# A fused attention and expert kernel: queries' lower halves first, smaller first loads, and the first router inside the score loop

## The edit

The four lower steps now come first and the four upper ones after them, with a new order of issue. The operands of the first pair are loaded ahead of those of the other pairs, in transfers of 32 rows and 96 rows instead of 128. A step's maxima are placed by one DMA instead of two. Projection, residual, normalisation and router of the first 512 tokens (D, W, N, X, R, C) lie inside the last two strings of ISSUE and take buffers of the score ring. One filler matmul goes before each score group ahead of the first B.

```diff
 ISSUE = (
-    "AAAAAAAAAATAAAA",
-    "BABABAABAPABAPTABAPAPAA",
-    "BABABAPABHBAABPBABAABPTBAABPBAABPABA",
-    "BAPBPTBAPABABHBA",
-    "BAABPBAABPBAPPABTPABAPABHBAPBAABPBABABAA",
-    "BPBAPTBAABPBAABP",
-    "BAABPBTAABPBPABHBAPBAABPBAABPBAABPAB",
-    "BPBTHBPBPBPBP",
-    "BBPBHBPBPPBBPBHBPBPBDPBBPWBPPPXRG")
-DD_AT, WO_AT, X_AT, ROUTER_AT, GATE_AT = 1, 2, 4, 4, 4
-RES_D, NORM_AT, GATE_D = 1, 2, 4
-SCALE_AFTER = ((), (), (0,), (1,), (2,), (3,), (4,), ())
+    "AAAAAAAAATAAAA",
+    "BABABABABTBAAAPA",
+    "BAABPTBAABABPABPA",
+    "BHBAPTBAAPBAPABPABAPA",
+    "BAPABPABHBTPAABPABPA",
+    "BHBAPBAPABABHBAPBAABPBAABPABPTBAABPBAA",
+    "BPBAPBAPABABAPBAABPBAABABPBTABHABPBAA",
+    "BPABPBAABPABAPBABAPBAABPBHBTBDBPB",
+    "BPBPBPBPPBWBPBNPBHBPBPBXBBPBRCPPPH")
+DD_AT, WO_AT, X_AT, ROUTER_AT = 3, 3, 4, 4
+COPY_AT, COPYX_AT, GATE_AT = 2, 4, 4
+SCALE_D, RES_D, NORM_AT, GATE_D = 1, 2, 3, 4
-BUSY_START = 14
+BUSY_START = 18
+BUSY_EARLY = 1
-STEPS = [(pair, half) for pair in range(NPAIR) for half in (1, 0)]
+STEPS = [(pair, half) for half in (1, 0) for pair in range(NPAIR)]
...
-        def load_operands(queue, n, qk, part, done=None):
+        def load_operands(queue, n, qk, part, later, done):
+            heads = slice(PAIR, HEADS) if later else slice(0, PAIR)
+            rows = slice(FIRST_ROWS, P) if later else slice(0, FIRST_ROWS)
             for t in range(TERMS)[PART_TERMS[qk][part]]:
-                queue.dma_start((Qop, Kop)[qk][t:P:PITCH, n, :, :],
-                                QP[:, qk, part, n * W5:(n + 1) * W5]).then_inc(done or s_ld[n], 16)
+                queue.dma_start((Qop, Kop)[qk][t:P:PITCH, n, heads, :],
+                                QP[rows, qk, part, n * W5:(n + 1) * W5]).then_inc(done, 16)
...
-                for h in range(2):
-                    r0 = HALF * h + MROW
-                    sp.dma_start(...).then_inc(s_m[s], 16)
+                sp.dma_start(Qop[MROWS, 1 - half, PAIR * pair:PAIR * (pair + 1), :].rearrange("k w (t q) -> k (w t) q", t=GT),
+                             MT[:, s, :]).then_inc(s_m[s], 16)
...
             for s in range(len(STEPS)):
                 place_maxima(s)
+                if s < PARTS:
+                    sp.wait_ge(s_cut[1][0], (2, 4, 5)[s])
+                    for later in range(2):
+                        load_operands(sp, 1, 0, s, later, s_ldq[1][later])
...
+                if n < EARLY_GROUPS:
+                    keep_busy(first, BUSY_EARLY)
...
+                if kind == "D":
+                    dve.wait_ge(s_oT2, 1)
+                    dve.tensor_copy(OTT[:, 0:W5], ps[:, bank, :]).then_inc(s_ring, 1)
+                if kind == "W":
+                    dve.wait_ge(s_w2, 16 * 13)
+                    residual(0, bank, s_ring)
+                    dve.wait_ge(s_ring, RING_AT["W", 0] + 1)
+                    stats(tiles_of(0), lambda t: X[:, t, :], ffn[0]["var"])
+                if kind == "N":
+                    normalise_first()
+                if kind == "X":
+                    dve.wait_ge(ffn[0]["xt"], 1)
+                    dve.tensor_copy(FXT[:, 0:W5], ps[:, bank, :]).then_inc(s_ring, 1)
+                if kind == "R":
+                    logits(0, 0, bank, s_ring, RING_AT["R", 0] + 1)
+                if kind == "C":
+                    choose(0, 0)
```

More of the change, by code:

```diff
@@ L80 @@
 CLEARED = 7
-MROW = TERMS
 PARTS = 3
 ROWLEN = 2 * PARTS * PAIR * GT
+MROW, MPITCH = TERMS, 3 * PITCH
+MROWS = slice(MROW, MROW + (2 * PARTS - 1) * MPITCH + 1, MPITCH)
+FIRST_ROWS = PAIR * 2 * HD
 TWO_ONES = 1.0 + 0x3F80 * 2.0 ** -23
@@ L183 @@
     ORDER.append((kind, n))
-    if kind in "ATH":
+    if kind in "ATDWXR" or kind == "H" and n < LAST:
         RING_AT[kind, n] = len(RING_AT)
+SCALE_AFTER, scaled, squared, headed, rows_seen = {}, 0, 0, 0, 0
+for kind, n in ORDER:
+    if kind in "ATDWNXRC":
+        squared = headed
+    if kind == "H":
+        squared, headed = headed, headed + 1
+    if kind == "B" and n + 1 == items_to(ITEMS[n][0]) and ITEMS[n][0] + 1 == rows_to(ROWS[ITEMS[n][0]][0]):
+        SCALE_AFTER[ROWS[ITEMS[n][0]][0]] = range(scaled, squared)
+        scaled = squared
+EARLY_HEADS = scaled
+FIRST_B = ORDER.index(("B", 0))
+EARLY_GROUPS = sum(kind == "A" for kind, _ in ORDER[:FIRST_B])
 def hybrid_kernel(nc, x_d, pick_d, wqT_d, wkT_d, wvT_d, woT_d, lam_d, bwq_d, bwk_d, bwv_d, bwo_d, omT_d,
@@ L341, in hybrid_kernel @@
         s_cut = [[sem(f"steps_of_cutting_{n}_{c}") for c in "qk"] for n in range(NG)]
-        s_ld = [sem(f"operands_loaded_{n}") for n in range(NG)]
-        s_ldq = sem("first_q_operands_loaded")
+        s_ldk = [[sem(f"k_operands_loaded_{n}_{later}") for later in range(2)] for n in range(NG)]
+        s_ldq = [[sem(f"q_operands_loaded_{n}_{later}") for later in range(2)] for n in range(NG)]
         s_m = [sem(f"maxima_placed_{s}") for s in range(len(STEPS))]
@@ L363, in hybrid_kernel @@
         s_mv = sem("head_variances_ready")
+        s_mvl = sem("last_head_variances_ready")
         s_root = sem("head_roots_ready")
@@ L386, in hybrid_kernel @@
         LA_A, LA_B = (6, 4, 6, 4, 6), (7, 5, 7, 5, 7)
-        HT_BANKS, WO_BANKS = (2, 4), (3, 5)
+        HT_BANK, WO_BANK = 4, 5
         PART_TERMS = ((slice(0, 5, 2), slice(1, 6, 4), slice(3, 4)), (slice(1, 4), slice(4, 6), slice(0, 1)))
-        PART_ORDER = [(part, qk) for part in range(PARTS) for qk in (1, 0)]
-        def load_operands(queue, n, qk, part, done=None):
+        def load_operands(queue, n, qk, part, later, done):
+            heads = slice(PAIR, HEADS) if later else slice(0, PAIR)
+            rows = slice(FIRST_ROWS, P) if later else slice(0, FIRST_ROWS)
             for t in range(TERMS)[PART_TERMS[qk][part]]:
-                queue.dma_start((Qop, Kop)[qk][t:P:PITCH, n, :, :],
-                                QP[:, qk, part, n * W5:(n + 1) * W5]).then_inc(done or s_ld[n], 16)
+                queue.dma_start((Qop, Kop)[qk][t:P:PITCH, n, heads, :],
+                                QP[rows, qk, part, n * W5:(n + 1) * W5]).then_inc(done, 16)
         def by_tile(heads):
@@ L442, in place_maxima @@
                 sp.wait_ge(s_ring, RING_AT["T", s] + 1)
-                for h in range(2):
-                    r0 = HALF * h + MROW
-                    sp.dma_start(Qop[r0:r0 + PARTS * PITCH:PITCH, 1 - half, PAIR * pair:PAIR * (pair + 1), :
-                                     ].rearrange("k w (t q) -> k (w t) q", t=GT),
-                                 MT[ROWLEN // 2 * h:ROWLEN // 2 * (h + 1), s, :]).then_inc(s_m[s], 16)
+                sp.dma_start(Qop[MROWS, 1 - half, PAIR * pair:PAIR * (pair + 1), :].rearrange("k w (t q) -> k (w t) q", t=GT),
+                             MT[:, s, :]).then_inc(s_m[s], 16)
             for n in range(NG):
                 sp.wait_ge(s_clear[n], 2)
[L451 to L455, removed]
+                for later in range(2):
+                    for part in range(PARTS):
+                        sp.wait_ge(s_cut[n][1], (2, 4, 5)[part])
+                        load_operands(sp, n, 1, part, later, s_ldk[n][later])
             for s in range(len(STEPS)):
                 place_maxima(s)
+                if s < PARTS:
+                    sp.wait_ge(s_cut[1][0], (2, 4, 5)[s])
+                    for later in range(2):
+                        load_operands(sp, 1, 0, s, later, s_ldq[1][later])
             ov = out_d.rearrange("(t p) d -> p t d", p=P)
@@ L515, in _ @@
             pool.wait_ge(s_clear[0], 2)
-            for part in range(PARTS):
-                pool.wait_ge(s_cut[0][0], (2, 4, 5)[part])
-                load_operands(pool, 0, 0, part, s_ldq)
+            for later in range(2):
+                for part in range(PARTS):
+                    pool.wait_ge(s_cut[0][0], (2, 4, 5)[part])
+                    load_operands(pool, 0, 0, part, later, s_ldq[0][later])
             link(pool.memset(Vu[:, :, :, VD:32], 0.0))
@@ L617, in _ @@
                     split(GROUPS[n][0])
+                    if GROUPS[n][0] == 0:
+                        early_loads()
+                    if GROUPS[n][0] == 1:
+                        late_constants()
                 if kind == "B":
@@ L625, in _ @@
                                 scale_heads(k)
-                if kind == "H":
+                if kind == "H" and n < LAST:
                     add_heads(n)
-                if kind == "H" and n >= LAST - 2:
-                    scale_heads(n)
-            layer_rstd(ffn[0], 0, range(0, GT))
+                if kind == "W":
+                    layer_rstd(ffn[0], 0, range(0, GT))
+            for k in range(EARLY_HEADS, LAST):
+                scale_heads(k)
             root(LAST)
@@ L661, in _, with copy_normalised, cut @@
                      ).then_inc(s_clear[1], 1)
-            for g in range(NG):
+            def copy_normalised(g):
                 act.wait_ge(s_xt, g + 1)
                 act.copy(XT[:, g * W5:(g + 1) * W5], ps[:, g, :]).then_inc(s_xte, 1)
-            for n in range(NG):
```

(135 more changed lines are left out.)

75 lines of the change are left out of this document (17 added, 58 removed).

## The computation

```python
x = x + diff_attention(layernorm(x))        # 8 heads, each the difference of two causal softmax maps
x = x + experts(layernorm(x))               # router over 8 experts, the best one, times its gate
x = x + linear_attention_block(layernorm(x))
x = x + experts(layernorm(x))

def diff_attention(x):                      # S = 1024, D = 128, head size 8
    scores = einsum('bhqd,bhkd->bhqk', q, k)            # 16 maps
    attn = softmax(scores + causal)
    w = attn[:, :, 0] - lam * attn[:, :, 1]
    o = einsum('bhqk,bhkd->bhqd', w, v)
    o = o * rsqrt(mean(o * o) + eps) * (1 - LAMBDA_INIT)
    return o.reshape(B, S, D) @ Wo.T

def experts(x):
    probs = softmax(x @ router_w + router_b)
    return max(probs) * (x @ expert_w[argmax(probs)] + expert_b[argmax(probs)])
```

## Baseline

| | before |
|---|---|
| median of 3 runs | 246.41 us (245.75 to 246.55) |
| the profiled execution's own time | 245.38 us |
| its span on the slowest core | 243.6 us (cores 238.6 to 243.6) |
| TensorE, VectorE, ScalarE, GpSimd busy | 79%, 67%, 54%, 34% of the span |
| mean granted TensorE clock, die 0 and die 1 | 0.904 and 0.903 |

### Profiler output for the unedited kernel

The page is one execution under the profiler, slowest core; times in us unless marked ns, Lnnn a source line. Parts: engine busy times, 40 slices in busy tenths (PEclk is TensorE's granted clock), DMA queues, the critical chain, the costliest instruction groups (busy, mean ns, idle before and its releaser), DMA issues.

```text
span 243.6 us, 4130 instructions; the slowest of 8 cores (238.6 to 243.6 us)
## 1 busy us (share of the span) xinstructions
PE 191.9 (79%) x1489; PEld 94.9 (39%) x1489; DVE 164.1 (67%) x325; ACT 130.9 (54%) x319; POOL 82.9 (34%) x192
## 2 busy tenths in 40 slices
PE   7582445887899899889888878669899999986980
PEld 7341211232324433334232322335445447873630
DVE  3757679979999899999950110452898897443266
ACT  5047000626788887798878974213652974521231
POOL 6738560131114712673179553302030022101100
PEclk9889555579999999999999995877999999999996
DMA  5539920000000000000000000000000000000000
GB/s 132 141 111 250 211 49 3 0 1 4 4 2 4 1 3 1 3 2 5 1 1 4 1 3 0 0 1 0 3 1 0 0 0 0 3 1 0 3 0 22
DMA packets 7860, 5.91 MB, mean 24 GB/s; under 512 B 2104, under 2 KB 7360, under 8 KB 7840
## 3 DMA queue, kind: packets, MB, share of 16 engines
q1 hardware_dynamic: 6832, 4.53, 7.8%
q0 software_dynamic: 480, 0.86, 1.4%
q10 hardware_dynamic: 528, 0.26, 0.4%
HBM read 2.27 MB, written 0.13 MB: 10 GB/s over the span
## 4 chain that ended last, share of the span: by engine, by line
PE 38%; DVE 29%; ACT 10%; POOL 7%; issue 6%; SPq 4%; DMA 4%; POOLq 0%; DVEq 0%; ACTq 0%
DVE NP L1261 10%; PE ps L919 9%; PE ps L899 6%; ACT E L695 6%; DVE arena L1393 5%; SPq L397 4%; PE ps L872 3%; POOL arena L604 3%; PE ps L936 2%; PE ps L823 2%; DVE arena L1208 2%; PE ps L1059 2%; DMA X<-x 2%; DVE NM L1261 2%; DMA Qop<-arena 2%
## 5 line engine op out<-in xcount | busy, mean ns | idle before, releaser
L695 ACT ACTIVATE E<-ps 128x512 f32<-128x512 f32 (+2 forms) x160 | 80.0, 554 | 44.7 <-PE ps L899 43.8
L1261 DVE TENSOR_REDUCE NP<-ps 128x2 f32<-128x1024 f32 (+3 forms) x56 | 61.2, 1142 | 4.9 <-PE ps L872 2.6
L872 PE MATMUL ps<-Kop,Qop 64*128 64x512 bf16 (+3 forms) x192 | 33.3, 374 | 17.5 <-DMA Kop<-arena 6.4
L919 PE MATMUL ps<-E,Vu 128*32 128x512 f32 (+3 forms) x384 | 42.6, 523 | 0.4 <-POOL E L557 0.4
L899 PE MATMUL ps<-Qop,Kop 64*128 64x512 bf16 (+3 forms) x192 | 30.9, 346 | 8.5 <-ACT E L695 8.1
L557 POOL TENSOR_SCALAR_AFFINE_SELECT E<-E 128x512 f32<-128x512 f32 x32 | 20.3, 635 | 42.0 <-ACT E L695 42.0
L1261 DVE TENSOR_REDUCE NM<-ps 128x2 f32<-128x1024 f32 (+3 forms) x24 | 23.7, 1041 | 4.8 <-PE ps L879 4.6
L780 ACT ACTIVATE arena<-ps,WG 128x128 f32<-128x128 f32 x72 | 19.9, 394 | 9.8 <-PE ps L992 5.7
L872 PEld LDWEIGHTS ps<-Kop,Qop 64*128 64x128 bf16 x192 | 9.8, 98 | 34.2 <-DVE NP L1261 15.6
L899 PEld LDWEIGHTS ps<-Qop,Kop 64*128 64x128 bf16 x192 | 8.4, 95 | 35.3 <-ACT E L695 30.1
L992 PE MATMUL ps<-ew,arena 128*128 128x512 f32 x40 | 21.2, 653 | 0.0
(11 more groups left out here) (168 smaller groups left out, 262.6 us busy)
## 6 DMA issues: line engine op xcount, KB each, us to landing
Kop<-arena SPq DMA_DIRECT2D x12, 128.0 KB, 3.9
Qop<-arena POOLq DMA_DIRECT2D x6, 128.0 KB, 4.3
Qop<-arena SPq DMA_DIRECT2D x6, 128.0 KB, 3.9
w<-b_w SPq DMA_DIRECT2D x2, 256.0 KB, 3.9
ew<-f_ew SPq DMA_DIRECT2D x1, 512.0 KB, 5.9
X<-x SPq DMA_DIRECT2D x1, 256.0 KB, 5.0
X<-x ACTq DMA_DIRECT2D x1, 256.0 KB, 5.3
Qop<-MT SPq DMA_DIRECT2D x16, 6.0 KB
```

The lines of the kernel that those rows point to most:

```text
L695: act.activation(dst, src.rearrange("p (x q) -> p x q", x=len(heads)), ACT.Exp, scale=SCORE_SCALE).then_inc(s_exp, 1)
L872: last = pe.matmul(ps[:, first + h, j * width:(j + 1) * width], Qop[r, i // GT, PAIR * pair + x, i % GT * P:(i % GT + 1) * P], Kop[r, k0 / ...
L919: last = pe.matmul(ps[col:col + 32, PV_BANK, W5 - width:W5], Vu[:, PAIR * STEPS[s][0] + x, kt, :], E[:, row % ESLOTS, 2 * x + h, W5 - widt ...
L1261: dve.tensor_reduce(to[:, :, heads[0]:heads[-1] + 1, i % GT], ps[:, first:first + 2, 0:len(heads) * (k1 - k0)].rearrange("p h (x w) -> p h ...
```

## On the chip

Faster: a run takes 6.8% less time than it did.

| | before | after |
|---|---|---|
| median | 246.08 us (245.65 to 246.55, 4 runs) | 229.39 us (228.69 to 230.25, 4 runs) |
| ratio | | 0.932, 95% interval 0.927 to 0.937 |
| span of the slowest core | 243.6 us | 227.1 us (cores 222.8 to 227.1) |
| mean granted clock, die 0 and die 1 | 0.904, 0.903 | 0.953, 0.969 |

What follows compares the result with a forecast made beforehand. Operand transfers, then VectorE's row maxima with TensorE close behind, then a serial chain after the score loop were taken to bound the kernel. 4.5 + 6 - 1 = 9.5 us took 246.4 to 236.9 us, range 232 to 242.

Steps and rivals of the forecast that it cites:

- The gap after the loop: Tail: with the first tokens' projection, normalisation, transposes and router inside the loop, the 6 us before the bias matmul go.
- The start: Before the score loop: earlier first score and no wait for upper-half operands, together 5.5 us; exponentials start near 37.
- The first score: Start: with 32 rows transferred first, a quarter of the bytes, it begins near 22.5 instead of 25.94, 3.5 us earlier.
- The wait for upper operands: Second step, at 33.72 us: it needs no upper-half operands any more, so the 2.28 us wait goes.
- the loop's end moves about 4.5 us: End of the score loop: 5.5 us from the start, about 1 us from fillers, 2 us lost to added work.
- 1 us gained by fillers: Score loop, 36 to 50 us at clock 0.50: fillers may lift TensorE's clock earlier, worth about 1 us.
- 2 us lost to router work inside the loop: Score loop: transposes and router matmuls of some 2 us enter, with copies and small VectorE operations; counted as 2 us lost.
- 1 us lost: Rest of the tail: the last head products' transposes are issued later among the experts, costing 1 us.

## Review

### Why the time fell by 16.7 us and the prediction said 9.5

The main cause has two halves of about equal size. On the slowest core of the profiled executions the span fell by 16.5 us. The score loop ended 8.2 us earlier (156.33 to 148.12 us), mostly since the first pair's operands come first and the next steps need none of the late ones. And the part from the loop's end to the kernel's end became 8.3 us shorter, since the chain that stood there (residual, normalisation, transposes and router of the first 512 tokens) now runs inside the loop, behind an earlier projection.

**What was right.** The gap after the loop was forecast to go, at 6 us. It was 6.1 us on that core and is 0 now. With normalisation, transposes and router alone put behind the loop again the gap came back at 6.3 us (median of cores) and the time at 243.7 to 244.1 us. The start was forecast to bring the exponentials forward by 5.5 us, and the first one did come 5.5 us earlier (43.24 to 37.74 us). That sum is partly luck. The first score, put 3.5 us earlier, came 4.6 us earlier on the slowest cores and 5.7 in the median (25.6 to 19.9). The wait for upper operands (2.28 us), put at 2 us, is gone, but the way from the first score to the first exponential became only 0.9 us shorter.

Of the 5.7 us, splitting the loads gives 3.8: with all heads in one transfer again the first score came that much later, and the kernel took 235.8 us against 229.4. The other 1.9 us were there with whole loads as well, and so not the split's. The run without fillers, whose first score came 1.7 us later than with them, suggests the added fillers at the start; as its first score chunk came 0.8 us earlier all the same, that part earns nothing.

**The step that failed first: "the loop's end moves about 4.5 us".** It moved 8.2 us. The forecast had 1 us gained by fillers and 2 us lost to router work inside the loop, so that the loop behind the first exponential would be 1 us longer. On the slowest cores it became 2.7 us shorter (113.1 to 110.4 us), and this is the whole miss of 3.7 us. In the median core, from the first score chunk to the loop's end, it became 0.9 us shorter (111.4 to 110.5).
- Two microseconds were charged for the router work inside the loop. No cost was measured: from the first chunk to the loop's end it takes 110.5 us with it and 110.7 us with the chain behind the loop (medians, one execution each). In the last 23 us of the loop VectorE is mostly idle (slices at 2, 1, 6 and 2 tenths), and on the slowest core TensorE, busy 7.7 of 10 us from 130 to 140 us before, is busy all of them now.
- The fillers were credited with 1 us. Without them the kernel takes 229.26 us, the same.
- A fall of the clock inside the loop was overlooked. From 140 to 150 us three of the eight cores of the kernel before, the slowest among them, had a granted clock of 0.68 to 0.86, and these took 113.3 to 113.7 us from the first chunk to the loop's end; the five others, at 1.00, took 110.7 to 111.7. In the changed kernel the clock was 1.00 on all eight. With the old order of steps and the chain behind the loop it fell again on three cores (0.75 to 0.81).
- A wait was overlooked. Before, the transposes of the first tokens' heads needed the last but one step and waited for GpSimd, 1.8 us on every core. In the kernel before, TensorE:

```profile
146.32 0.63 PE L823 MATMUL ps<-ident,arena 128*128 128x128 f32 x4 [1.83 <-POOL arena L613]
```

With the lower steps first those heads are ready long ahead, and the transposes at 126.20 us wait for nothing. What this wait alone is worth was not tried. Whether it brought the clock down is not shown: five cores had the same wait and kept a clock of 1.00 up to 150 us.

**The second step that failed: "1 us lost" behind the loop.** It was 2.15 us won. Before, the gap let the clock fall to 0.52, so that it took 2.8 us from the first bias matmul to the last heads' products and takes 1.5 us now (1.3 us). From these products to the end it is 0.85 us shorter, as they themselves took 1.81 us and take 1.00. The later place of the last transposes cost little: from the last heads' products to the end it takes 78.4 us in the kernel before, and 78.4 to 78.8 on six of eight cores with the new places and the gap. The two steps together miss 3.7 + 3.15 us, nearly all of the 7.2 us between forecast and result.

**The two halves of the loop's gain need each other.** With the old order of steps, the router behind the loop and all else new, the kernel was as fast as before (ratio 1.000, 0.996 to 1.004): the first score was 4.9 us earlier, but VectorE waited 4.6 us in the second step for the upper queries' operands. With the new order and whole loads the loop ended at 152.1 us (median of cores), only 1.8 us before the old one. With both it ended at 146.1.

**What stays open.** With the chain behind the loop, the device time is 14 us above the changed kernel while the median core is 9.2 us above. The slowest core ended the loop 3.1 us later than the changed kernel's slowest, and it was one of two that had the lower clock for longer and needed nearly 3 us more behind the gap; why either happened was not found. So the 14 us are not the price of the gap alone. That the single DMA for a step's maxima gains or costs anything was not tried alone; it is in the run with the old order, which equals the kernel before.

The Trainium skill, "TensorE: Matmul & The Clock Gate", section "What's actually happening", says that the throttled state is the default and activity lifts it. The traces agree for these two kernels: 0.52 after the stretch in which TensorE was busy 2.23 of 6 us, 1.00 where it was busy 5.91 of 6. With the gap put back, one core kept 0.50 for 12 us in which TensorE was busy 11.6, so the return was not prompt on every core.

### What to carry to other kernels

An early transfer gains only as much as the steps behind it can use: split the load and order the work so that the second and third step need only what has landed. A serial chain between two dense stages cost its own length here, 6.1 us, and then 2.15 us for the slow clock behind it, and the device time is that of the unluckiest core; put its links into the late part of the stage ahead, where an engine is idle, and start on data that is complete early. When an order is undone to test it, look at what other engines have in their streams at that place, since a few constants in front of one mask, or a scaling in front of one root, were worth 2 to 3 us here.

### What the runs showed of the hardware

- Operand transfers of 128 KB, SBUF to SBUF, twelve from SyncE's and six from GpSimd's queue, landed after 6.5 and 6.2 us on the slowest core of the kernel with whole loads; those of 32 KB, issued ahead of the larger ones, after 3.6 and 3.4 us on the changed kernel's slowest. Size alone does not set this: in the kernel before, 128 KB landed after 3.9 to 6.4 us from SyncE's queue, depending on the core. The Trainium skill, "DMA: Bandwidth & Descriptors", section "Issuing engines are not separate DMA queues", says that transfers started by different engines interleave on the same 16 DMA engines, and both queues being slowed alike (6.5 and 6.2 us) agrees with it.
- After a gap of 6.4 us with little TensorE work, one core was granted half clock for 12 us in which TensorE was busy 11.6 us; on another core of the same execution the clock was full again after 6 us. The spans of the eight cores, which all execute the same program, then lay 10 us apart (231.6 to 241.8), against 4.3 us in the changed kernel.
- With one filler matmul ahead of each of the first score groups and 18 instead of 14 at the start, the clock from 25 to 50 us was up to 0.97 on some cores and 0.59 on others, against 0.56 to 0.74 without, with no effect on the time.
